# One transformer block on one core: the written-out orders of all five queues are replaced by new ones

## The chip, the core and the metric

The kernel runs on one core of a Trainium2 chip. A core has TensorE (PE: matrix products, with the weight loads shown as PEld), VectorE (DVE), ScalarE (ACT), GpSimd (POOL) and SyncE (SP), which here only issues transfers. Each engine takes its instructions in the order in which they are written and waits at semaphores for the others. The metric is the device time of one execution in microseconds, the median of several.

## The reference

```python
h = patches(x) @ W.T + b + pos_emb                 # 64 images, 16 tokens each, width 256
h = h + attention(layernorm(h))                    # 16 heads of 16, causal over 16 tokens
h = h + experts(layernorm(h))
# attention, per head: q_c = rms(W_UQ W_DQ x), k_c = rms(W_UK W_DKV x), v = W_UV W_DKV x
# q = [q_c, W_QR q_c], k = [k_c, W_KR x], softmax(q k / 4 + causal) v, then W_O
# experts: y_e = relu(x W1[e] + b1[e]) W2[e] + b2[e], e = 0..3, hidden width 1024
# u = sigmoid(x Wu + bu); the first ceil(4 u) terms, expert (s + i - 1) % 4 with weight u / i, are summed
```

The token count is 1024, the width 256. All is float32.

## The kernel before, in words

The 1024 tokens are eight groups of 128 (g = 0 to 7), tokens on the partitions. Each group passes the same steps. The names in brackets are the words of the order lists, and each word is one short function that waits for its inputs, issues its instructions and raises one semaphore.

- TensorE: `patch.g.c` (six chunks c; each is two matmuls in the profile), `hnt` (two transpositions of the normalised group), `proj` (projections), `keys` (transposes keys and queries, adds the rotary part), `scores` (33 small matmuls), `probs` (two transpositions), `context` (32 small ones), `x2t` (two transpositions of the second normalised group). `setup` and `setupv` multiply the attention weights once.
- VectorE: `resid` (L772), `stats` (L775 to L777), `norm` and `x2` (L787), `values` (transposes v, L802), `sums` (L795), `normqk` (L807 to L817), `softmax` (L835, L836), `context` (L844 to L847 and the second statistics), `logits` (L853), `x2t` (the low half of the transposed group, L859), `setupv` (L759), `setupw` (L763 to L768), `route`, `conditions`, `weights`.
- ScalarE: `hnt` (L561), `squares` (L565), `root`, `queries` (L579), `exp`, `probs`, `x2t` and others.
- GpSimd: `power` and `power2`, the inverse square root for `norm` and `x2` (L690).

Some steps may stand on more than one engine: the spread of the keys (`keys`, L648 on ScalarE, L826 on VectorE), the spread of the values (`values`, L591 on ScalarE, L699 on GpSimd).

The expert products are made in float32 by three rounded products: each weight piece and each hidden piece is split into a high half (the rounded number) and a low half (the rest). There are 12 weight matrices to load (m = 0 to 11, w1 and w2 in turn for six loads), four pieces of 256 KB each (q = 0 to 3). A piece i = 4m + q is transferred by `w.i` on SP into a ring of six buffers, its high half is made by `hi.m.q` (ScalarE L625 or GpSimd L710), its low half by `lo.m.q` (GpSimd L719 or VectorE L898). Both kinds are chained: `hi` of a piece waits for the `hi` before it, `lo` for the `lo` before it, whichever engine does them. `w.i` waits until the low half of piece i - 6 is done. `hi` of m = 4 and later waits until the matrix two loads before is no longer used.

The experts run in ten units n (an expert and two or four groups): `up.n.fc` (six matmuls, 256 or 512 wide) fills a bank, ScalarE makes `hidden.n.fc` (L637, L638), VectorE its low half `low.n.fc` (L903), TensorE takes it in `down.n.fc` (six or twelve matmuls), VectorE adds the sums with `mix.n` (L928). Units 0 and 2 (expert 0) and 1 and 3 (expert 1) have two groups; the attention of groups 2 to 7 is interleaved with units 0 to 5.

The patches of group g are loaded by SP (`x.g`), into the place of group g - 4. TensorE's matmuls all have line L366; transpositions have L406 (`hnt`), L428 and L432 (`keys`), L454 (`probs`), L472 (`x2t`). The order of all this is five lists of words, one for each engine. A loop reads them:

```python
for kind, *at in program(POOL_ORDER):
    if kind == "power":
        pool.wait_ge(stats_ready, at[0] + 1)
        rsqrt(at[0], std_ready)
    ...
    elif kind == "hi":
        split_hi(*at)
    elif kind == "lo":
        split_lo(*at)
```

Of the kernel before, what the change touches and what calls it, by code (L numbers as in the profile page):

```python
# [61 lines left out]
scores.3 probs.2 up.1.1 down.0.2 context.2 up.1.2 probs.3 hnt.5 down.0.3 up.1.3 down.0.4 context.3 x2t.2 up.1.4  # L62
down.0.5 up.1.5 down.0.6 up.1.6 proj.4 x2t.3 down.0.7 up.1.7 down.1.0 proj.5 up.2.0 down.1.1 up.2.1 down.1.2 up.2.2
down.1.3 up.2.3 down.1.4 up.2.4 down.1.5 keys.4 up.2.5 down.1.6 up.2.6 down.1.7 up.2.7 down.2.0 scores.4 hnt.6
keys.5 up.3.0 down.2.1 up.3.1 scores.5 down.2.2 probs.4 hnt.7 up.3.2 down.2.3 up.3.3 probs.5 context.4 down.2.4
up.3.4 context.5 down.2.5 up.3.5 down.2.6 up.3.6 down.2.7 up.3.7 x2t.4-5 down.3.0 up.4.0 down.3.1 up.4.1 proj.6-7
# [13 lines left out]
queries.3 exp.2 hidden.0.7 hidden.1.0 probs.2 hidden.1.1 exp.3 hidden.1.2 probs.3 hnt.5 hidden.1.3 x2t.2  # L80
hidden.1.4-6 x2t.3 sigmoid.1 values.4 hidden.1.7 squares.4 hidden.2.0 squares.5 hidden.2.1 root.4 hidden.2.2 root.5
hidden.2.3-4 queries.4 hidden.2.5 keys.4 hidden.2.6-7 hi.4.0-2 queries.5 exp.4 hidden.3.0-1 probs.4 exp.5 hidden.3.2
probs.5 hidden.3.3 hnt.6 hidden.3.4 hnt.7 hi.4.3 hidden.3.5-7 x2t.4-5 hidden.4.0-1 squares.6-7 hidden.4.2 root.6
# [959 lines left out]
```

## Time and profile before

| what | us |
|---|---|
| median of 3 runs | 254.39 (254.23 to 254.67) |
| the profiled execution | 254.25 |
| its span, first to last instruction | 252.2 |
| TensorE busy in it | 245.6 |
| VectorE, ScalarE, GpSimd busy | 163.6, 150.0, 85.4 |
| granted TensorE clock | 1.00 of full speed |

The span is what the trace covers; the 2.05 us by which the profiled execution is longer lie outside it. A busy time is the time in which an engine executes; a matmul is counted until its end in the pipeline, so that short waits between two of them can be hidden in it. In timelines a row gives the start, the length, the engine, the line, the operation and the tiles, and in brackets the idle time of the engine before it with what ended it.

### The profile page before, as it was taken

Reading aid. Unit: us, or ns where it says so; the run is one execution under the profiler, and the core shown is the slowest. Engines: PE = TensorE matmul, PEld = TensorE weight load, DVE = VectorE, ACT = ScalarE, POOL = GpSimd, SP = SyncE. Lnnn points to the kernel's source line nnn. Section 1 sums busy time; section 2 is a strip of 40 time slices with the busy share of each in tenths; the row PEclk is TensorE's granted clock in tenths of the full one; section 3 lists DMA queues with packets and bytes.
Section 4 is the critical chain, followed back from the end, with each engine's and each line's share of the span. In section 5 each row is a group of like instructions: output and inputs, shape, how many; then the busy total and the mean of one; then the engine's idle time right before and its main releaser. Section 6 shows DMA issues by size and latency. Waiting matters only on the chain.

```text
span 252.2 us, 5282 instructions
## 1 busy us (share of the span) xinstructions
PE 245.6 (97%) x2056; PEld 221.5 (88%) x2056; DVE 163.6 (65%) x386; ACT 150.0 (59%) x298; POOL 85.4 (34%) x92
## 2 busy tenths in 40 slices
...
DMA packets 13464, 19.02 MB, mean 75 GB/s; under 512 B 1136, under 2 KB 8960, under 8 KB 13440
## 3 DMA queue, kind: packets, MB, share of 16 engines
...
## 4 chain that ended last, share of the span: by engine, by line
PE 88%; DVE 3%; DMA 2%; SPq 2%; POOL 2%; ACT 1%; issue 1%; POOLq 0%; DVEq 0%; ACTq 0%
PE psum L366 84%; DMA raw<-w 2%; POOL w1l L719 2%; ACT w1h L625 1%; PE psum L406 1%; PE psum L454 1%; PE psum L428 1%; PE psum L432 1%; PE psum L472 1%; SPq L314 1%; SPq L336 0%; DVE nk L787 0%; DVE w1l L898 0%; SPq L343 0%; DVE x2t_l L859 0%
## 5 line engine op out<-in xcount | busy, mean ns | idle before, releaser
L637 ACT ACTIVATE hid_h<-psum,keep_sb 128x512 fp32r<-128x512 f32 (+1 forms) x80 | 48.5, 606 | 64.2 <-PE psum L366 59.2
L903 DVE TENSOR_TENSOR hid_l<-hid,hid_h 128x512 fp32r<-128x512 f32 (+1 forms) x80 | 49.9, 636 | 51.1 <-ACT hid L638 50.9
L366 PE MATMUL psum<-w2h,hid_h 128*128 128x256 f32 x256 | 73.3, 286 | 0.0
L366 PE MATMUL psum<-w2h,hid_l 128*128 128x256 f32 x256 | 72.4, 283 | 0.0
L366 PE MATMUL psum<-w2l,hid_h 128*128 128x256 f32 x256 | 72.4, 283 | 0.0
L366 PE MATMUL psum<-x2t_h,w1h 128*128 128x512 f32 (+1 forms) x160 | 57.3, 358 | 1.2 <-DVE x2t_l L859 1.2
L366 PE MATMUL psum<-x2t_l,w1h 128*128 128x512 f32 (+1 forms) x160 | 56.0, 350 | 0.0
L366 PE MATMUL psum<-x2t_h,w1l 128*128 128x512 f32 (+1 forms) x160 | 55.5, 347 | 0.0
L366 PEld LDWEIGHTS psum<-w2h,hid_h 128*128 128x128 f32 x256 | 48.9, 191 | 2.4
L366 PEld LDWEIGHTS psum<-w2l,hid_h 128*128 128x128 f32 x256 | 48.9, 191 | 1.7
L366 PEld LDWEIGHTS psum<-w2h,hid_l 128*128 128x128 f32 x256 | 48.9, 191 | 0.0
L638 ACT ACTIVATE hid<-psum,keep_sb 128x512 f32<-128x512 f32 (+1 forms) x80 | 48.3, 604 | 0.0
L366 PEld LDWEIGHTS psum<-x2t_h,w1h 128*128 128x128 f32 x160 | 30.4, 190 | 4.0 <-issue 1.5
L366 PEld LDWEIGHTS psum<-x2t_h,w1l 128*128 128x128 f32 x160 | 30.2, 189 | 4.2
L366 PEld LDWEIGHTS psum<-x2t_l,w1h 128*128 128x128 f32 x160 | 30.4, 190 | 2.0
L699 POOL TENSOR_SCALAR vs<-vt,keep_sb 128x256 f32<-128x256 f32 x24 | 23.6, 1005 | 13.9 <-DVE vt L802 13.7
L719 POOL TENSOR_TENSOR w2l<-raw,w2h 128x512 fp32r<-128x512 f32 x12 | 16.0, 1336 | 22.7 <-ACT w2h L625 19.7
L710 POOL CAST w1h<-raw 128x512 fp32r<-128x512 f32 x12 | 10.4, 865 | 32.7 <-issue 31.8
L690 POOL TENSOR_TENSOR rstd<-rstd,keep_sb 128x1 f32<-128x1 f32 x16 | 10.1, 634 | 32.9 <-DVE rstd L777 32.9
L719 POOL TENSOR_TENSOR w1l<-raw,w1h 128x512 fp32r<-128x512 f32 x12 | 15.9, 1328 | 11.3 <-ACT w1h L625 10.4
L928 DVE SCALAR_TENSOR_TENSOR acc<-psum,wmix,acc 128x256 f32<-128x256 f32 x32 | 13.7, 477 | 9.0 <-PE psum L366 9.0
L366 PE MATMUL psum<-head_sb,xt 128*128 128x256 f32 x72 | 17.9, 382 | 0.0
...
## 6 DMA issues: line engine op xcount, KB each, us to landing
...
```

What stands on the lines that cost most here:

```text
L314: sp.dma_start(xt[:, g % XR - 1, :, :], x[g]).then_inc(ld_x[g % XR], 16)
L366: return pe.matmul(o, a, b, start=first, stop=last, skip_group_check=not group)
L406: r = pe.transpose(hnt_bank(g)[:, c * P:(c + 1) * P], normed[:, g % 4, c * P:(c + 1) * P], ident)
L428: pe.matmul(keys_t(g)[:, c * P:(c + 1) * P], kbuf[:, g % 4, c * P:(c + 1) * P], ident, start=c == 0, stop=False, is_transpose=True, skip_g ...
L637: act.activation(hid_h[:, fc, 0:width], ps, ACT.Relu, bias=b1)
L638: act.activation(hid[:, k % HR, 0:width], ps, ACT.Relu, bias=b1).then_inc(hid_ready, 1)
L690: pool.tensor_tensor(r, r, kp("power"), ALU.pow).then_inc(ready, 1)
L699: r = pool.tensor_scalar(vs[:, g % 2, :, :, :, n, 0:HD].rearrange("p c j h d -> p (c j h) d"), vt[:, g % 2, :, :].rearrange("p c (x d) -> ...
L710: pool.tensor_copy(wslots(m)[0][:, q * 512:(q + 1) * 512], raw[:, i % RAW, :]).then_inc(wh_ready, 1)
L719: pool.tensor_tensor(lo[:, f], raw[:, i % RAW, :], hi[:, f].bitcast(F32), ALU.subtract).then_inc(wl_ready, 1)
L903: dve.tensor_tensor(hid_l[:, fc, 0:width], hid[:, k % HR, 0:width], hid_h[:, fc, 0:width].bitcast(F32), ALU.subtract).then_inc(hidl_ready, 1)
L928: r = dve.scalar_tensor_tensor(acc[:, g, :], l2_sums(n, j), wmix[:, g, e:e + 1], acc[:, g, :], ALU.mult, ALU.add)
```

## The change

The five order strings are replaced. No function, no buffer, no wait and no transfer is otherwise altered. Words change place within a list, and some `hi`, `lo`, `keys` and `values` change list, that is, engine: `lo` on GpSimd from 24 to 35 and on VectorE from 24 to 13; `hi` on GpSimd from 20 to 24 and on ScalarE from 28 to 24; `keys` on VectorE from 4 to 7 and on ScalarE from 4 to 1; `values` on GpSimd from 6 to 5 and on ScalarE from 2 to 3. On TensorE, steps of neighbouring groups (2 and 3, 4 and 5, 6 and 7) now stand next to each other or one expert step apart. The core of the diff:

```diff
 SP_ORDER = """
-w.0-5 x.4 w.6-7 x.5 w.8 x.6 w.9 x.7 w.10-11 b2 w.12-47
 """
 PE_ORDER = """
-patch.0.0-5 setup patch.1.0-1 setupv patch.1.2-5 hnt.0 patch.2.0-1 proj.0 patch.2.2 hnt.1 patch.2.3-4 proj.1
-patch.2.5 patch.3.0 keys.0 patch.3.1-5 scores.0 patch.4.0 keys.1 patch.4.1-5 probs.0 patch.5.0 hnt.2 patch.5.1-3
-hnt.3 scores.1 context.0 patch.5.4-5 probs.1 patch.6.0-3 context.1 x2t.0 patch.6.4-5 patch.7.0-4 proj.2 x2t.1
-patch.7.5 up.0.0 proj.3 up.0.1-2 keys.2 up.0.3-4 hnt.4 scores.2 up.0.5-6 keys.3 up.0.7 down.0.0 up.1.0 down.0.1
...
-down.3.2 up.4.2 down.3.3 up.4.3 down.3.4 up.4.4 down.3.5 up.4.5 keys.6 down.3.6 up.4.6 down.3.7 up.4.7 scores.6
-down.4.0 up.5.0 down.4.1 keys.7 probs.6 up.5.1 down.4.2 up.5.2 scores.7 down.4.3 context.6 probs.7 up.5.3 context.7
...
+patch.0.0-5 setup patch.1.0-1 setupv patch.1.2-5 hnt.0 patch.2.0-1 proj.0 patch.2.2-5 hnt.1 patch.3.0-3 proj.1
+keys.0 hnt.2 patch.3.4-5 patch.4.0 scores.0 patch.4.1-5 patch.5.0 keys.1 patch.5.1 probs.0 patch.5.2-4 scores.1
+context.0 patch.5.5 patch.6.0-1 probs.1 patch.6.2 hnt.3 patch.6.3-5 context.1 patch.7.0 proj.2 patch.7.1-5 x2t.0-1
+proj.3 up.0.0-2 keys.2 up.0.3-4 scores.2 hnt.4 up.0.5-6 keys.3 up.0.7 down.0.0 up.1.0 down.0.1 scores.3 probs.2
+up.1.1 down.0.2 up.1.2 probs.3 down.0.3 up.1.3 context.2-3 hnt.5 down.0.4 up.1.4 down.0.5 up.1.5 down.0.6 up.1.6
+down.0.7 x2t.2-3 up.1.7 down.1.0 proj.4 up.2.0 proj.5 down.1.1 up.2.1 down.1.2 up.2.2 down.1.3 up.2.3 keys.4
...
+up.4.5 down.3.6 up.4.6 down.3.7 proj.6-7 up.4.7 down.4.0 up.5.0 down.4.1 keys.6-7 up.5.1 scores.6 down.4.2 scores.7
+up.5.2 probs.6 down.4.3 probs.7 up.5.3 context.6-7 down.4.4 up.5.4 down.4.5 up.5.5 x2t.6 down.4.6 x2t.7 up.5.6
...
 ACT_ORDER = """
-hi.0.0-2 hnt.0 squares.0 hnt.1 root.0 squares.1 hi.0.3 hi.1.0 root.1 queries.0 values.1 hi.1.1-2 exp.0 queries.1
-keys.1 hnt.2 probs.0 hi.1.3 hi.2.0 exp.1 hi.2.1-2 probs.1 hi.2.3 hi.3.0 hnt.3 hi.3.1 x2t.0 hi.3.2 sigmoid.0
-squares.2 x2t.1 root.2 hidden.0.0 hi.3.3 squares.3 hidden.0.1-2 root.3 queries.2 hidden.0.3-4 hnt.4 hidden.0.5-6
...
+hnt.0 hi.0.1 squares.0 values.0 root.0 hnt.1 hi.0.3 hi.1.0-2 squares.1 queries.0 hnt.2 hi.1.3 root.1 values.1 exp.0
+queries.1 probs.0 hi.2.1 exp.1 probs.1 hnt.3 hi.3.0-3 squares.2 x2t.0-1 root.2 squares.3 hidden.0.0-2 queries.2
+root.3 hidden.0.3-4 hnt.4 hidden.0.5-6 queries.3 exp.2 hidden.0.7 hidden.1.0 probs.2 exp.3 hidden.1.1 probs.3
...
 DVE_ORDER = """
-position resid.0 stats.0 norm.0 setupv setupw resid.1 stats.1 norm.1 values.0 sums.0 normqk.0 values.1 sums.1
-resid.2 keys.0 normqk.1 resid.3 softmax.0 stats.2-3 norm.2 resid.4 stats.4 norm.3 softmax.1 context.0 resid.5
-logits.0 x2.0 lo.2.0 context.1 logits.1 resid.6 x2t.0 x2.1 norm.4 route.0 conditions.0 lo.2.1 values.2 sums.2 x2t.1
-resid.7 lo.2.2 normqk.2 values.3 low.0.0 sums.3 low.0.1 keys.2 low.0.2 normqk.3 low.0.3-4 lo.2.3 low.0.5 softmax.2
-low.0.6 keys.3 stats.5-6 low.0.7 softmax.3 stats.7 norm.5 context.2 logits.2 low.1.0 x2.2 low.1.1 context.3 logits.3
...
+position resid.0 stats.0 setupv norm.0 setupw resid.1 stats.1 lo.0.1 values.0 norm.1 sums.0 resid.2 stats.2 normqk.0
+norm.2 values.1 keys.0 sums.1 resid.3 softmax.0 normqk.1 resid.4 stats.3 keys.1 stats.4 norm.3 softmax.1 context.0
+resid.5 stats.5 resid.6 logits.0 context.1 x2.0 lo.3.0 x2.1 resid.7 sums.2 x2t.0-1 norm.4 values.2-3 normqk.2
+low.0.0-1 sums.3 keys.2 normqk.3 low.0.2-5 softmax.2 low.0.6 keys.3 lo.3.1 stats.6 softmax.3 low.0.7 low.1.0 stats.7
...
+lo.6.1 low.4.3-4 x2t.4-5 low.4.5 mix.3 low.4.6 values.6 sums.6 values.7 sums.7 normqk.6-7 low.4.7 low.5.0 keys.6
+lo.7.3 keys.7 softmax.6 low.5.1 softmax.7 low.5.2 context.6-7 x2.6 low.5.3-4 logits.6 x2.7 logits.7 route.2
...
 POOL_ORDER = """
-power.0 lo.0.0-2 power.1 values.0 lo.0.3 lo.1.0-1 power.2 lo.1.2 power.3-4 lo.1.3 power2.0-1 values.2-3 lo.3.0-3
-power.5-7 power2.2-3 values.5 lo.4.0-2 power2.4 lo.4.3 power2.5 hi.5.0-3 hi.6.0-2 values.6-7 hi.6.3 hi.7.0-3
-power2.6-7 hi.8.0-3 lo.9.0-3 hi.10.0 lo.10.0 hi.10.1 lo.10.1 hi.10.2 lo.10.2 hi.10.3 lo.10.3
+power.0 hi.0.0 lo.0.0 power.1 hi.0.2 lo.0.2 power.2 lo.0.3 lo.1.0-3 hi.2.0 lo.2.0 power.3-4 lo.2.1 hi.2.2-3 lo.2.2
+power.5 power2.0 lo.2.3 power2.1 values.2-3 lo.3.2 power.6 lo.3.3 power.7 power2.2-3 values.4-5 hi.4.0 lo.4.1
+hi.4.2-3 lo.4.2-3 hi.5.0 lo.5.0 hi.5.1 lo.5.1 hi.5.2 lo.5.2-3 power2.4-5 lo.6.2-3 hi.7.0-1 lo.7.0-1 values.6
+hi.7.2-3 lo.7.2 power2.6-7 lo.8.1 hi.9.0 lo.9.0 lo.9.2 hi.9.3 hi.10.0-3 lo.9.3 lo.10.0-3 hi.11.0 lo.11.0 hi.11.1
+hi.11.3 lo.11.2
```

## Rows read from the trace of the kernel before

**Rows 1.** The page: span, and busy time of each engine.

```profile
span 252.2 us, 5282 instructions
...
PE 245.6 (97%) x2056; PEld 221.5 (88%) x2056; DVE 163.6 (65%) x386; ACT 150.0 (59%) x298; POOL 85.4 (34%) x92
```

**Rows 2.** The list of waits, TensorE.

```profile
PE psum L406 <- DVE nk L787: 1.5, 1, 1.5
```

**Rows 3.** Timeline of TensorE: start, length, instructions, [idle before].

```profile
11.01 0.71 PE L366 MATMUL psum<-hnt,hid 128*128 128x128 f32 x4 [0.19 <-DVE hnt L759]
...
15.68 0.60 PE L366 MATMUL psum<-head_sb,xt 128*128 128x256 f32 x2
17.75 0.44 PE L406 MATMUL psum<-keep_sb,nk 128*128 128x128 f32 x2 [1.47 <-DVE nk L787]
...
21.94 2.32 PE L366 MATMUL psum<-head_sb,xt 128*128 128x256 f32 x10
24.10 0.27 PE L366 MATMUL psum<-causal_b,ident_b 128*128 128x256 bf16 x1
...
30.84 0.27 PE L366 MATMUL psum<-causal_b,ident_b 128*128 128x256 bf16 x1
...
40.71 0.60 PE L366 MATMUL psum<-head_sb,xt 128*128 128x256 f32 x2
42.48 0.36 PE L366 MATMUL psum<-x2t_h,w1h 128*128 128x256 f32 x1 [1.18 <-DVE x2t_l L859]
...
46.01 0.38 PE L428 MATMUL psum<-keep_sb,nk 128*128 128x128 f32 x2
```

**Rows 4.** Busy time by stretches of 10 us: PE, PEld, DVE, ACT, POOL.

```profile
40.00:50.00 10.00, 8.82 (x92) 7.77 (x92) 9.49 (x24) 8.83 (x21) 7.65 (x8) 1.00 0.18 54
50.00:60.00 10.00, 10.00 (x136) 9.41 (x136) 9.32 (x27) 8.39 (x20) 7.02 (x7) 1.00 0.40 133
```

**Rows 5.** Timeline of ScalarE, 11 to 15 us.

```profile
11.82 2.08 ACT L625 ACTIVATE w1h<-raw 128x512 fp32r<-128x512 f32 x3 [2.59 <-DMA raw<-w]
```

**Rows 6.** Timeline of GpSimd, 9 to 30 us.

```profile
12.53 4.20 POOL L719 TENSOR_TENSOR w1l<-raw,w1h 128x512 fp32r<-128x512 f32 x3 [2.36 <-ACT w1h L625]
...
27.26 1.27 POOL L719 TENSOR_TENSOR w2l<-raw,w2h 128x512 fp32r<-128x512 f32 x1
```

**Rows 7.** Timeline of VectorE, 9 to 47 us.

```profile
12.81 1.13 DVE L768 SCALAR_TENSOR_TENSOR wqk<-keep_sb 128x16 f32<-128x16 f32 x1
...
14.99 0.15 DVE L777 TENSOR_SCALAR rstd<-mv 128x1 f32<-128x1 f32 x1
...
27.32 1.35 DVE L787 TENSOR_SCALAR nk<-acc,mv,rstd 128x256 f32<-128x256 f32 x1
...
31.76 0.42 DVE L835 TENSOR_REDUCE mx<-psum 128x16 f32<-128x256 f32 x1 [1.50 <-PE psum L366]
...
44.43 0.58 DVE L817 TENSOR_TENSOR nk<-nk,wqk 128x256 f32<-128x256 f32 x1
```

**Rows 8.** Groups of VectorE, 9 to 46 us: busy us, mean ns, idle.

```profile
L787 DVE TENSOR_SCALAR nk<-acc,mv,rstd 128x256 f32<-128x256 f32 x7 | 3.7, 544 | 2.8 <-POOL rstd L690 2.8
...
L898 DVE TENSOR_TENSOR w1l<-raw,w1h 128x512 fp32r<-128x512 f32 x3 | 2.2, 749 | 0.0
...
L826 DVE TENSOR_TENSOR ks<-psum,keep_sb 128x1024 f32<-128x1024 f32 x1 | 1.2, 1225 | 0.1
```

**Rows 9.** Groups of GpSimd: busy us, mean ns, idle before them.

```profile
L699 POOL TENSOR_SCALAR vs<-vt,keep_sb 128x256 f32<-128x256 f32 x24 | 23.6, 1005 | 13.9 <-DVE vt L802 13.7 <-POOL vs L699 0.2
...
L710 POOL CAST w1h<-raw 128x512 fp32r<-128x512 f32 x12 | 10.4, 865 | 32.7 <-issue 31.8 <-POOL w1h L710 0.8 <-POOL w2h L710 0.2
```

**Rows 10.** Timeline of TensorE, 117.8 to 120 us.

```profile
117.86 0.28 PE L366 MATMUL psum<-w2h,hid_h 128*128 128x256 f32 x1
...
118.57 0.40 PE L366 MATMUL psum<-x2t_h,w1h 128*128 128x512 f32 x1
...
119.96 0.28 PE L366 MATMUL psum<-causal_b,ident_b 128*128 128x256 bf16 x1
```

More of the change, by code:

```diff
@@ L62 @@
[L62 to L66, printed above, removed]
@@ new lines @@
+proj.3 up.0.0-2 keys.2 up.0.3-4 scores.2 hnt.4 up.0.5-6 keys.3 up.0.7 down.0.0 up.1.0 down.0.1 scores.3 probs.2
+up.1.1 down.0.2 up.1.2 probs.3 down.0.3 up.1.3 context.2-3 hnt.5 down.0.4 up.1.4 down.0.5 up.1.5 down.0.6 up.1.6
+down.0.7 x2t.2-3 up.1.7 down.1.0 proj.4 up.2.0 proj.5 down.1.1 up.2.1 down.1.2 up.2.2 down.1.3 up.2.3 keys.4
+down.1.4 up.2.4 keys.5 down.1.5 scores.4 up.2.5 down.1.6 scores.5 up.2.6 down.1.7 up.2.7 probs.4-5 down.2.0 up.3.0
+hnt.6-7 down.2.1 up.3.1 down.2.2 up.3.2 down.2.3 up.3.3 down.2.4 up.3.4 down.2.5 up.3.5 down.2.6 up.3.6 context.4-5
@@ L75 @@
+down.6.5 up.7.5 down.6.6 up.7.6 down.6.7 up.7.7 down.7.0 up.8.0 down.7.1 up.8.1 down.7.2 up.8.2 down.7.3 up.8.3
+down.7.4 up.8.4 down.7.5 up.8.5 down.7.6 up.8.6 down.7.7 up.8.7 down.8.0 up.9.0 down.8.1 up.9.1 down.8.2 up.9.2
+down.8.3 up.9.3 down.8.4 up.9.4 down.8.5 up.9.5 down.8.6 up.9.6 down.8.7 up.9.7 down.9.0-7
 """
 ACT_ORDER = """
[L77 to L78 removed]
@@ L79 @@
-squares.2 x2t.1 root.2 hidden.0.0 hi.3.3 squares.3 hidden.0.1-2 root.3 queries.2 hidden.0.3-4 hnt.4 hidden.0.5-6
[L80 to L83, printed above, removed]
@@ new lines @@
+root.3 hidden.0.3-4 hnt.4 hidden.0.5-6 queries.3 exp.2 hidden.0.7 hidden.1.0 probs.2 exp.3 hidden.1.1 probs.3
+hidden.1.2-3 sigmoid.0 hnt.5 hidden.1.4-5 x2t.2-3 hidden.1.6-7 squares.4 hidden.2.0 root.4 squares.5 hidden.2.1-2
+root.5 hidden.2.3 queries.4 hidden.2.4 queries.5 keys.5 hidden.2.5 exp.4-5 hidden.2.6-7 hi.4.1 hidden.3.0 probs.4-5
+hidden.3.1-2 hnt.6 sigmoid.1 hidden.3.3 hnt.7 hidden.3.4-7 hidden.4.0 hi.5.3 hidden.4.1 hi.6.0 hidden.4.2 hi.6.1
+hidden.4.3 hi.6.2-3 hidden.4.4 x2t.4-5 hidden.4.5-6 squares.6-7 root.6-7 hidden.4.7 hidden.5.0 values.7 queries.6-7
```

30 lines of the change are left out of this document (13 added, 17 removed).

## The prediction

> **What bounds the kernel now.** The page comes first: TensorE is busy 245.6 of 252.2 us, VectorE 65%, ScalarE 59%, GpSimd 34% [rows 1]. TensorE's idle time is all that an order can win, 6.6 us with its start and the tail. The list of its waits has as its largest entry 1.5 us for VectorE's normalised rows (L406 <- L787, [rows 2]); the next, 1.2 us, is for the low half of a transposed group. The timeline of TensorE puts them at 17.75 and at 42.48 us and shows more than the idle figure: the single chunk of patch group 2 that starts at 15.68 lasts until 17.75, 2.07 us, where five chunks take 24.10 - 21.94 = 2.16 us, 0.43 each. The true loss is 1.64 us. Likewise the chunk that starts at 40.71 lasts 1.77 and loses 1.34: the idle shown is shorter than the loss by some 0.16 us, the end of a matmul that is still in the pipeline. A third wait, for VectorE's copy, stands at 11.01 with 0.19 of idle, so about 0.35 [rows 3]. All told 3.3 us lie open; the list has no wait of TensorE behind 42.48. The windows show that VectorE is nearly full just where this would be won, 9.49 and 9.32 of 10 us [rows 4].
>
> **Why the first wait exists.** The first expert piece is usable at 11.82 [rows 5]. GpSimd then takes three low halves in a row, 4.20 us from 12.53, and the inverse square root for group 1, whose input was ready at 15.14, stands behind them [rows 6, 7].
>
> **The change, part by part.** No instruction is added in sum; 48 high and 48 low halves, 8 key spreads and 8 value spreads only change engine. GpSimd's low halves go from 24 to 35, its high halves from 20 to 24, its values from 6 groups to 5; VectorE's low halves fall from 24 to 13, its key spreads rise from 4 to 7; ScalarE has 24 high halves for 28, 1 key spread for 4, 3 value groups for 2. What is off TensorE's path costs nothing as long as TensorE's own work covers it; the sum is therefore made of TensorE's waits.
>
> *First wait.* power.1 now stands behind one high half and one low half: 11.82 + 0.87 (the mean of GpSimd's casts, [rows 9]) + 0.1 + 1.40 = 14.2. It is free when VectorE delivers at 15.14 and ends near 15.7. norm.1 has lo.0.1 (0.75) and values.0 (0.44) ahead of it on VectorE [rows 8]: 15.14 + 1.2 + 0.4 = 16.7. TensorE has four chunks of group 2 before hnt.1 instead of one, and comes there at 15.68 + 3 x 0.43 + 0.43 = 17.4. The wait goes: -1.64.
>
> *setupv before norm.0* on VectorE: the copy no longer stands behind a normalisation that waits for GpSimd, -0.35. But proj.0 needs the weights of setupw, and their last small instruction stood 1.13 us, until 13.94, while the first of GpSimd's three low halves ran, a third of 4.20 us from 12.53 [rows 6, 7]. GpSimd is as busy then in the new order, so proj.0 (1.31 us, begun at 14.37 to end at 15.68) can begin near 14.1: I take -0.30.
>
> *The new orders of hnt.2, keys.0 and scores.* keys.0 follows proj.1 at once. TensorE would come to it near 20.4 (14.1, two projections of 1.31, eight chunks, a transposition of 0.22), VectorE's chain norm.1, sums.0, resid.2, stats.2, normqk.0 is about 3.9 us from 16.4, so 20.3. There is no slack, and GpSimd now runs halves without pause. The price of a collision is in the trace: norm at 27.32 took 1.35 us beside a low half at 27.26 that ended at 28.53, against 0.41 for its six equals (7 x 0.544 less 1.35, over 6): 0.94 [rows 6 to 8]. Two of the three instructions at risk (norm.1, the last of normqk.0, norm.2) give 0 to 1.9; I take +0.8. Up to scores.1 the new order has one chunk more and hnt.3 less, +0.21, so scores.1 starts at 30.84 + 0.21 - 1.64 - 0.30 + 0.8 = 29.9 (29.1 to 31.0).
>
> The collisions are what the Trainium skill, "SBUF — State Buffer", section "SBUF: two separate sides", describes: GpSimd and a VectorE instruction with two SBUF inputs (or in a two-port mode) hold a shared port pair exclusively, for the whole instruction. The trace agrees for the pair at 27.3. By the rule every low half moved to GpSimd is a 1.3 us lock on the engine that is nearly full, which speaks against this change; the rival below prices it.
>
> *The second wait.* From softmax.1 to the end of normqk.2 VectorE took 31.76 to 45.01, 13.25 us [rows 7]. In the new order this stretch drops two low halves (1.4), logits.1 (0.4), and route.0 with conditions.0 (0.55), and adds stats.5 (0.75) and values.3 (0.35): 12.0 us. It begins 0.92 after scores.1 starts, as before (31.76 - 30.84): 30.8 + 12.0 = 42.8, plus collisions. GpSimd has about five halves in it (lo.2.0, lo.2.1, hi.2.2, hi.2.3, lo.2.2) against one before; none of them may matter or four may (3.8 us); I take 1.2: 44.1. TensorE itself needs from scores.1 to keys.2 the old 46.01 - 30.84 = 15.17, less the 1.34 waited, plus hnt.3, less a chunk: 13.6, so 43.5. keys.2 starts near 44.1 against 46.01: 1.9 won. up.0.0, three steps earlier (2.2 us), has its x2t.1 about 2.8 us before normqk.2 ends, and waits little.
>
> *What is given back.* (1) VectorE is then only about 1 us ahead while TensorE is 1.9 ahead, and VectorE's 40 to 60 us are full [rows 4]; scores.2, scores.3 and the transpositions of probabilities follow its keys and softmaxes. I take +0.4, between nothing and 0.9. (2) The expert stream is interrupted by attention 27 times instead of 26; the first matmul pair after an interruption is about 0.1 us wider: +0.1. (3) scores.7. High halves of load 3's second matrix may start only when down.3.7 has ended, right before proj.6. GpSimd then does hi.7.0-1, lo.7.0-1, values.6, hi.7.2-3, lo.7.2: 4 x 0.87 + 3 x 1.4 + 4 x 1.0 [rows 9] with the gaps of 0.1 = 12.2, then VectorE lo.7.3 and keys.7, 1.9: 14.1 to 14.3. TensorE comes to scores.7 after two projections (2.54), up.4.7 and 5.0 and 5.1 (1.39 each), down.4.0, 4.1, 4.2 (twice the 0.71 of a two-group one, 1.43 each), keys of two groups, scores.6 and two changes of kind: 13.7 [rows 10]. Between no wait and 1.0; I take +0.3.
>
> Sum: the profiled execution is 254.25 us, its span 252.2 and 2.05 around it. -1.9 + 0.4 + 0.1 + 0.3 = -1.1: 253.15. The median of the runs is 0.14 above the profiled one, so 253.2 is forecast.
>
> **Rivals.** *All of it arrives.* TensorE reaches keys.2 without waiting, 3.3 us early less a switch and little else: 251.5 to 252.2. For it: after 42.48 the old order has no gap at all in 200 us, so orders of this kind can fit the durations. Against it: VectorE at 9.5 of 10.
>
> *No change that can be told.* The start is won, and VectorE's queue from 44 to 60 us takes it back: (1) above is not 0.4 but the whole lead of TensorE over VectorE, and (3) costs its 1.0. 1.9 - 0.9 - 0.1 - 1.0 leaves 0.1, 254.1. For it: VectorE does more key spreads, 1.22 us each [rows 8].
>
> *Slower: the port.* Collisions with GpSimd between 16 and 45 us. With three in front of scores.1 it starts at 31.0, softmax.1 at 32.0, and with three more on the stretch of 12.0 (2.8) normqk.2 ends at 46.8: keys.2 0.8 later than now, with scores.7's wait and the switch together +1.9, or +0.5 with an easy scores.7: 254.8 to 256.1, 255.4 in the middle. It decides from the point where VectorE loses more than about 4.0 us in all in 16 to 45 us to GpSimd; in the present trace the visible ones there (13.9 and 27.3) cost 1.9. For it: about four more GpSimd halves there. Against it: GpSimd's values.0, 3.7 us, leave this stretch.
>
> **How the numbers follow.** A measurement here tells 0.2%, 0.5 us, from no change. My forecast 0.47 (its own range 252.4 to 253.8), all of it arriving 0.15, no change 0.19, slower 0.19. Faster by over 0.5 us is all of the first two, 0.62, less 0.02 for the forecast's edge: 0.60; within it 0.21; slower 0.19. The range 251.7 to 255.2 leaves out the best tenth of the good case and the upper half of the slow one, and holds 8 in 10.
>
> **What would show it.** In the new profile: no idle of TensorE before hnt.1 near 17.4; power.1 on GpSimd at 15.2; keys.0 within 20.4 to 21.5; up.0.0 between 41.3 and 43 with proj.3 already done; keys.2 near 44.1; GpSimd busy some 12 us more in all; a gap of TensorE under 1 us before scores.7. If VectorE's normalisations between 16 and 32 us last 1.3 us, the port rival holds. The forecast is wrong if the DMA of a late patch group (x.5 or x.7, moved by one or two pieces on the queue of SP, where each may wait for a low half) lands after TensorE wants it: x.5 is now ahead of the two pieces that it stood behind, x.4 ahead of one, x.7 behind one more.

## The result and the profile after

The changed kernel takes 252.30 us (median of 4 runs, 252.15 to 252.58) against 254.53 (254.23 to 254.69) for the kernel before on the same chip, 0.9915 of it with a 95% interval of 0.9901 to 0.9929: 0.85% faster. The forecast was 253.2. The profiled execution, the slowest of the four (252.58), has a span of 250.5 us. Its page and its list of TensorE's waits, beside [rows 1, 2]:

```profile
PE 245.6 (98%) x2056; PEld 222.4 (89%) x2056; DVE 166.8 (67%) x378; ACT 145.6 (58%) x286; POOL 96.7 (39%) x103
```

```profile
PE psum L366 <- DVE vt L934: 1.2, 1, 1.2
PE psum L366 <- ACT hid L638: 0.4, 1, 0.4
PE psum L366 <- ACT qs L579: 0.3, 1, 0.3
PE psum L428 <- DVE nk L817: 0.3, 1, 0.3
PE psum L406 <- DVE nk L787: 0.2, 1, 0.2
```

TensorE is as busy as before, to the tenth, so the change is one of idle time. The wait of 1.5 us at L406 is down to 0.2; the first entry, 1.2 us, ends at the very start, before the first product. TensorE's timeline at the places of [rows 3]:

```profile
11.14 0.61 PE L366 MATMUL psum<-hnt,hid 128*128 128x128 f32 x4
...
17.43 0.38 PE L406 MATMUL psum<-keep_sb,nk 128*128 128x128 f32 x2
...
21.14 0.44 PE L428 MATMUL psum<-keep_sb,nk 128*128 128x128 f32 x2 [0.28 <-DVE nk L817]
...
22.42 0.44 PE L406 MATMUL psum<-keep_sb,nk 128*128 128x128 f32 x2 [0.19 <-DVE nk L787]
...
30.29 0.27 PE L366 MATMUL psum<-causal_b,ident_b 128*128 128x256 bf16 x1
...
39.83 0.85 PE L472 MATMUL psum<-keep_sb,nk 128*128 128x128 f32 x4
...
41.97 0.36 PE L366 MATMUL psum<-x2t_h,w1h 128*128 128x256 f32 x1
...
44.83 0.38 PE L428 MATMUL psum<-keep_sb,nk 128*128 128x128 f32 x2
```

hnt.1 (17.43) starts without idle time. In its place stand two shorter waits, at keys.0 (21.14) and hnt.2 (22.42). keys.2 starts at 44.83 instead of 46.01. What VectorE and GpSimd did there:

```profile
16.28 0.62 DVE L787 TENSOR_SCALAR nk<-acc,mv,rstd 128x256 f32<-128x256 f32 x1
...
19.89 1.19 DVE L817 TENSOR_TENSOR nk<-nk,wqk 128x256 f32<-128x256 f32 x1
21.00 1.36 DVE L787 TENSOR_SCALAR nk<-acc,mv,rstd 128x256 f32<-128x256 f32 x1
...
36.81 1.26 DVE L847 TENSOR_TENSOR acc<-acc,nk 128x256 f32<-128x256 f32 x1
...
39.78 0.40 DVE L787 TENSOR_SCALAR nk<-acc,mv,rstd 128x256 f32<-128x256 f32 x1
```

```profile
15.24 0.95 POOL L690 TENSOR_TENSOR rstd<-rstd,keep_sb 128x1 f32<-128x1 f32 x1 [1.31 <-DVE rstd L777]
...
19.52 1.28 POOL L719 TENSOR_TENSOR w1l<-raw,w1h 128x512 fp32r<-128x512 f32 x1
20.95 5.53 POOL L719 TENSOR_TENSOR w2l<-raw,w2h 128x512 fp32r<-128x512 f32 x4
...
36.52 1.27 POOL L719 TENSOR_TENSOR w1l<-raw,w1h 128x512 fp32r<-128x512 f32 x1
```

Three VectorE instructions that take 0.4 us when alone took 1.19, 1.36 and 1.26, each beside a low half of GpSimd (19.52, 20.95, 36.52): the end of normqk.0, norm.2, and the addition of context.1. GpSimd was busy 96.7 us instead of 85.4.

One summary serves for all that follows. The start differs between executions of one kernel: the first row of TensorE (twelve matmuls of patch group 0) took 3.04 us in the profile before, 3.58 in the one after and up to 3.97 later, so times are counted from the start of setupv (11.01 before, 11.14 after). From the start of the last step of unit 5, up.5.7, to the end of TensorE's last product every kernel took 103.30 us. The last two columns are read from one profiled execution of each kernel. Each ratio is to the kernel before as measured beside it (medians 254.31 to 254.53). The rest, in us:

| kernel | median | ratio to before, 95% interval | setupv to keys.2 | keys.2 to up.5.7 |
|---|---|---|---|---|
| before | 254.53 | | 34.99 | 100.28 |
| changed | 252.30 | 0.9915, 0.9901 to 0.9929 | 33.69 | 99.77 |
| e1 (of before) | 254.40 | 1.0003, 0.9993 to 1.0014 | 34.97 | 100.28 |
| e5 (of before) | 254.32 | 1.0002, 0.9993 to 1.0011 | 35.17 | 100.28 |
| e3 (of before) | 256.45 | 1.0095, 1.0072 to 1.0118 | 35.00 | 103.74 |
| e2 (of changed) | 253.56 | 0.9971, 0.9961 to 0.9980 | 33.74 | 100.74 |
| e8 (of changed) | 256.75 | 1.0081, 1.0063 to 1.0099 | 38.22 | 99.74 |
| e4 (of changed) | 252.69 | 0.9935, 0.9922 to 0.9949 | 33.93 | 99.78 |
| e6 (of changed) | 252.59 | 0.9930, 0.9917 to 0.9943 | 33.48 | 99.75 |
| e7 (of changed) | 252.40 | 0.9924, 0.9911 to 0.9936 | 33.67 | 99.39 |
| e9 (changed again) | 252.57 | 0.9919, 0.9903 to 0.9935 | 33.69 | 99.75 |
| e10 (of changed) | 252.39 | 0.9916, 0.9902 to 0.9931 | 33.85 | 99.77 |
| e11 (of changed) | 251.71 | 0.9887, 0.9871 to 0.9902 | 32.75 | 99.65 |
| e12 (of changed) | 251.47 | 0.9877, 0.9861 to 0.9894 | 32.73 | 99.74 |

Changed against before: 1.30 us won up to keys.2 and 0.51 behind it. Ahead of setupv another 0.36: from the products of setup (7.77 before, 8.26 after) to setupv it took 3.24 and then 2.88 us. That is 2.2 in all, less the late start of 0.5 in this execution the 1.7 between the spans. The two profiled executions of the changed kernel (second row and e9) agree within 0.02 us in both columns, so the columns tell apart what the medians can't. In two rows, e3 and e8, the profiled execution also had a lower granted clock for some us, which is taken up there.

### The profile page after: what moved, and what is told of

Same layout as the page of the kernel before. It is cut to its first block, busy times and chain, and to the rows that moved or that the text cites. A ratio compares the mean times of both kernels' runs of the same rounds, so it can differ in the third digit from the quotient of the medians.

```text
span 250.5 us, 5275 instructions
## 1 busy us (share of the span) xinstructions
PE 245.6 (98%) x2056; PEld 222.4 (89%) x2056; DVE 166.8 (67%) x378; ACT 145.6 (58%) x286; POOL 96.7 (39%) x103
## 3 DMA queue, kind: packets, MB, share of 16 engines
HBM read 17.64 MB, written 1.05 MB: 75 GB/s over the span
## 4 chain that ended last, share of the span: by engine, by line
PE 90%; POOL 3%; DVE 2%; ACT 2%; issue 2%; POOLq 0%; ACTq 0%
PE psum L366 87%; POOL vs L699 2%; PE psum L406 1%; PE psum L472 1%; PE psum L454 1%; POOL w2l L719 1%; ACT vs L591 1%; DVE nk L787 1%; ACT L571 0%; DVE nk L817 0%; PE psum L432 0%; PE psum L428 0%; ACT qs L579 0%; POOL w2h L710 0%; ACT nk L565 0%
## 5 line engine op out<-in xcount | busy, mean ns | idle before, releaser
L903 DVE TENSOR_TENSOR hid_l<-hid,hid_h 128x512 fp32r<-128x512 f32 (+1 forms) x80 | 54.3, 687 | 50.6 <-ACT hid L638 50.2
L719 POOL TENSOR_TENSOR w1l<-raw,w1h 128x512 fp32r<-128x512 f32 x17 | 23.4, 1379 | 38.1 <-DVE w1l L898 37.0
L719 POOL TENSOR_TENSOR w2l<-raw,w2h 128x512 fp32r<-128x512 f32 x18 | 23.7, 1314 | 5.4 <-DVE w2l L898 3.0
L699 POOL TENSOR_SCALAR vs<-vt,keep_sb 128x256 f32<-128x256 f32 x20 | 20.0, 1019 | 8.0 <-DVE vt L802 7.6
L710 POOL CAST w2h<-raw 128x512 fp32r<-128x512 f32 x12 | 9.0, 754 | 30.5 <-PE psum L366 17.2
L928 DVE SCALAR_TENSOR_TENSOR acc<-psum,wmix,acc 128x256 f32<-128x256 f32 x32 | 13.6, 476 | 9.2 <-PE psum L366 9.2
## 6 DMA issues: line engine op xcount, KB each, us to landing
raw<-w SPq DMA_DIRECT2D x48, 256.0 KB, 2.8
hid<-first SPq DMA_DIRECT2D x1, 256.0 KB, 4.5
```

The lines of the kernel that those rows point to most:

```text
L699: r = pool.tensor_scalar(vs[:, g % 2, :, :, :, n, 0:HD].rearrange("p c j h d -> p (c j h) d"), vt[:, g % 2, :, :].rearrange("p c (x d) -> ...
L710: pool.tensor_copy(wslots(m)[0][:, q * 512:(q + 1) * 512], raw[:, i % RAW, :]).then_inc(wh_ready, 1)
L719: pool.tensor_tensor(lo[:, f], raw[:, i % RAW, :], hi[:, f].bitcast(F32), ALU.subtract).then_inc(wl_ready, 1)
L903: dve.tensor_tensor(hid_l[:, fc, 0:width], hid[:, k % HR, 0:width], hid_h[:, fc, 0:width].bitcast(F32), ALU.subtract).then_inc(hidl_ready, 1)
L928: r = dve.scalar_tensor_tensor(acc[:, g, :], l2_sums(n, j), wmix[:, g, e:e + 1], acc[:, g, :], ALU.mult, ALU.add)
```

## Experiments: the first wait

**e1, of the kernel before.** POOL_ORDER: power.1 no longer stands behind three low halves.

```diff
-power.0 lo.0.0-2 power.1 values.0 lo.0.3
+power.0 lo.0.0 power.1 lo.0.1-2 values.0 lo.0.3
```

> The kernel before with one word moved: on GpSimd power.1 stands behind lo.0.0 instead of behind lo.0.2, nothing else. My theory: the first wait of TensorE was made by that place alone, so its 1.64 us before hnt.1 goes nearly whole (idle there below 0.2), and since both TensorE's and VectorE's chains behind it start earlier, most of it reaches the end: 252.9 to 253.4 us, 1.1 to 1.6 below the kernel before. Rival (the second wait decides): the idle before up.0.0 grows from 1.18 to about 2.8 us, because VectorE's chain up to x2t.1 is the bound, and the time stays within 0.4 us of before.

Measured: 1.0003 of before. VectorE's norm.1, and GpSimd beside it:

```profile
15.65 1.35 DVE L787 TENSOR_SCALAR nk<-acc,mv,rstd 128x256 f32<-128x256 f32 x1 [0.67 <-POOL rstd L690]
```

```profile
15.59 2.69 POOL L719 TENSOR_TENSOR w1l<-raw,w1h 128x512 fp32r<-128x512 f32 x2
```

power.1 was in time, but GpSimd went from it straight into lo.0.1, and norm.1 took 1.35 us instead of 0.4. hnt.1 started at 17.06, which counted from setupv is 0.49 earlier; at hnt.2 0.09 of it was left, at keys.2 nothing. The theory was wrong. The rival's time came, its mechanism didn't: up.0.0 came 31.44 us from setupv, as before (31.47), and the idle time before it did not grow.

**e5, of the kernel before.** The same, with values.0 between power.1 and the low halves, so that none of them can run beside norm.1.

```diff
-power.0 lo.0.0-2 power.1 values.0 lo.0.3
+power.0 lo.0.0 power.1 values.0 lo.0.1-2 lo.0.3
```

> The kernel before with power.1 behind lo.0.0 as in the first experiment, but with values.0 between it and lo.0.1: GpSimd then has nothing that it could start while norm.1 runs, since values.0 waits for the transposition behind norm.1. Theory (a low half directly behind power on GpSimd takes the port before the normalisation that power has released): norm.1 takes 0.41 us instead of 1.35, hnt.1 follows without idle, 1.4 to 1.6 us earlier than in the kernel before. How much reaches the end: if the start alone is what counts, 1.0 us or more (253.3 or less); if VectorE's and GpSimd's later queue is the bound up to up.0.0, under 0.4 us, as in the first experiment. I now hold the second. Rival on the port: norm.1 stays at 1.3 us, so its length has another cause.

```profile
15.78 0.41 DVE L787 TENSOR_SCALAR nk<-acc,mv,rstd 128x256 f32<-128x256 f32 x1 [0.67 <-POOL rstd L690]
...
27.78 1.34 DVE L787 TENSOR_SCALAR nk<-acc,mv,rstd 128x256 f32<-128x256 f32 x1 [1.91 <-POOL rstd L690]
```

```profile
20.27 4.12 POOL L719 TENSOR_TENSOR w1l<-raw,w1h 128x512 fp32r<-128x512 f32 x3
24.53 2.69 POOL L719 TENSOR_TENSOR w2l<-raw,w2h 128x512 fp32r<-128x512 f32 x2
27.18 0.57 POOL L690 TENSOR_TENSOR rstd<-rstd,keep_sb 128x1 f32<-128x1 f32 x1
```

```profile
29.18 0.44 PE L406 MATMUL psum<-keep_sb,nk 128*128 128x128 f32 x2 [1.42 <-DVE nk L787]
```

norm.1 took 0.41 us, hnt.1 started at 16.25 and the whole wait of [rows 3] was gone, with the steps to keys.1 (23.92) 1.5 us earlier. Then hnt.2 waited 1.42: power.2 (27.18) stood behind five low halves on GpSimd, and norm.2 behind it took 1.34. The time is that of the kernel before. The first wait was real, and to remove it alone is worth nothing: the next step of the same chain, late by the same low halves, takes the win.

**e8, of the changed kernel.** Is it GpSimd's low halves that make VectorE's instructions three times as long? lo.0.3 and lo.1.0 go from GpSimd to VectorE.

```diff
 POOL: -power.2 lo.0.3 lo.1.0-3
       +power.2 lo.1.1-3
 DVE:  -sums.1 resid.3 softmax.0 normqk.1
       +sums.1 resid.3 lo.0.3 softmax.0 normqk.1 lo.1.0
```

> The changed kernel with lo.0.3 and lo.1.0 moved from GpSimd to VectorE, behind resid.3 and behind normqk.1. Theory of the port: with no GpSimd low half there, the last instruction of normqk.0 (1.19 us now) and norm.2 (1.36 us) take 0.42 and 0.41; TensorE's waits at keys.0 and hnt.2, 0.86 us together, go, and scores.0 starts 0.8 us earlier. VectorE has 1.4 us more to do before keys.1, so by scores.1 at most 0.3 of it is left, and the time stays within 0.3 us of the changed kernel. Rival: the two instructions stay long, and the cause is not GpSimd.

```profile
19.97 0.41 DVE L816 TENSOR_TENSOR nk<-nk,wqk 128x256 f32<-128x256 f32 x1
20.31 0.41 DVE L786 TENSOR_SCALAR nk<-acc,mv,rstd 128x256 f32<-128x256 f32 x1
```

```profile
35.77 0.44 PE L453 MATMUL psum<-keep_sb,nk 128*128 128x128 f32 x2 [3.22 <-ACT nk L597]
```

```profile
36.00:38.00 2.00, 2.00 (x10) 1.63 (x9) 1.86 (x6) 1.67 (x5) 1.87 (x3) 0.68 0.50 137
38.00:40.00 2.00, 2.00 (x28) 1.26 (x30) 1.13 (x5) 1.82 (x3) 1.56 (x4) 0.50 0.27 96
```

The end of normqk.0 (19.97) and norm.2 (20.31) took 0.41 us each instead of 1.19 and 1.36, keys.0 and hnt.2 waited for nothing, and hnt.2 started at 21.64, 0.61 earlier than in the changed kernel counted from setupv (10.97 and 11.14). So it is shown, by their removal, that GpSimd's low halves make the two instructions long. But `lo` is chained, GpSimd stood idle for 7.87 us until VectorE had done its two, everything behind moved back (power.3 and power.4 to 33.47), and TensorE waited 3.22 us for the softmax of group 1. In the two rows of stretches behind it (columns: stretch, PE, PEld, DVE, ACT, POOL, granted clock) the clock is 0.68 in the mean and then 0.50, the lower of its two levels, 1.2 GHz and not 2.4; by 40 to 42 us it is back at 0.97. Four of the six executions of e8, the profiled one among them, have a mean clock of 0.992 or 0.993 and a span of 254.9 us; the two with 1.00 have 253.9 and 253.7. So the stall itself cost some 3.4 us, and in four executions the clock another 1.1. The expectation (within 0.3 us of the changed kernel) was missed by this chain of low halves, not by the collision.

## Experiments: the stretch from 36 to 45 us

**e4, of the changed kernel.** power2.1 next to power2.0, and the low half lo.3.0 taken from between x2.0 and x2.1.

```diff
 POOL: -power2.0 lo.2.3 power2.1
       +power2.0-1 lo.2.3
 DVE:  -context.1 x2.0 lo.3.0 x2.1   ...   keys.2 normqk.3
       +context.1 x2.0-1             ...   keys.2 lo.3.0 normqk.3
```

> The changed kernel with two low halves taken off VectorE's way to keys.2: lo.2.3 on GpSimd goes behind power2.1 (it held context.1's addition, 1.26 instead of 0.43 us), lo.3.0 on VectorE goes from between x2.0 and x2.1 to behind keys.2. Theory: VectorE is the bound from scores.1 to keys.2, its chain gets 0.83 + 0.68 us shorter, the waits before x2t.0, x2t.1 and up.0.2 (0.27 + 0.27 + 0.5) shrink by 0.6 to 1.0, and the time falls by 0.5 to 1.0 us below the changed kernel, 251.3 to 251.8 us. Rival (the full queue behind it takes it back): VectorE's work from 42 to 57 us is the same, a wait appears before scores.2, scores.3 or a later up, and the time falls by less than 0.25 us.

```profile
36.92 0.42 DVE L846 TENSOR_TENSOR acc<-acc,nk 128x256 f32<-128x256 f32 x1
...
38.98 1.35 DVE L786 TENSOR_SCALAR nk<-acc,mv,rstd 128x256 f32<-128x256 f32 x1 [0.44 <-POOL rstd L689]
```

The addition (36.92) was free, and lo.2.3, now started at 38.91, met x2.1 (38.98, 1.35 us) instead. The collision moved; setupv to keys.2 became 0.24 longer instead of 0.6 to 1.0 shorter.

**e6, of the changed kernel.** As e4, but values.2 stands between power2.1 and lo.2.3 on GpSimd, and lo.3.0 stands later, beside lo.3.1.

```diff
 POOL: -power2.0 lo.2.3 power2.1 values.2-3
       +power2.0-1 values.2 lo.2.3 values.3
 DVE:  -context.1 x2.0 lo.3.0 x2.1   ...   keys.3 lo.3.1
       +context.1 x2.0-1             ...   keys.3 lo.3.0-1
```

> The changed kernel with VectorE's way to x2t.1 cleared in earnest: lo.2.3 goes behind values.2 on GpSimd (behind power2.1 it only took the port from x2.1 instead of from context.1's addition), lo.3.0 goes behind keys.3 on VectorE. Theory: context.1's addition takes 0.43 and x2.1 0.41, x2t.0 and x2t.1 follow without the 0.27 each, TensorE is 0.5 to 0.8 us earlier at keys.2, and the ratio to the kernel before falls from 0.9915 to 0.989. Rival: ScalarE's table load and hidden.0.0 are the next bound at up.0.2, whose wait grows by what x2t saves; then TensorE gains under 0.2 us.

All of the chain was free now: addition 0.42, x2.0 and x2.1 0.41 each, x2.1 0.92 earlier counted from setupv (39.78 - 11.14 against 39.25 - 11.53). Only 0.21 of it reached keys.2, since TensorE had its patches to do first: it came to x2t.0 as far behind setupv as in the changed kernel (40.22 - 11.53 = 39.83 - 11.14), now without waiting there. Behind x2t.1 it then waited for VectorE's resid.7, which proj.3 needs and which itself waits for the last patch chunk; 0.33 went there. Neither text was right: the 0.5 to 0.8 of the theory didn't come, and the wait before up.0.2, which the rival let grow, shrank from 0.52 to 0.39.

**e9, e10, of the changed kernel.** e9 is the changed kernel itself. In e10 TensorE alone is altered, so that keys.0 and hnt.2 stand further back and patch chunks fill the place; by scores.1 it has done two chunks more.

```diff
-proj.1 keys.0 hnt.2 patch.3.4-5 patch.4.0 scores.0 patch.4.1-5 patch.5.0 keys.1 patch.5.1 probs.0 patch.5.2-4
-scores.1 context.0 patch.5.5 patch.6.0-1 probs.1 patch.6.2 hnt.3 patch.6.3-5 context.1 patch.7.0 proj.2 patch.7.1-5
+proj.1 patch.3.4-5 keys.0 patch.4.0-2 hnt.2 scores.0 patch.4.3-5 patch.5.0-2 keys.1 patch.5.3 probs.0 patch.5.4-5
+patch.6.0 scores.1 context.0 patch.6.1-3 probs.1 patch.6.4 hnt.3 patch.6.5 context.1 patch.7.0-1 proj.2 patch.7.2-5
```

> The changed kernel once more, on the chip on which the next two run, so that they can be read against it and not only against the kernel before. Expected by every theory: 252.2 to 252.6, 0.991 to 0.993 of the kernel before, span 250.2 to 250.7, waits of 0.45 and 0.41 at keys.0 and hnt.2, keys.2 about 1.2 before its 46.01 in the kernel before.

> The changed kernel with six of TensorE's patch chunks drawn ahead, one or two in each of the places where TensorE stood waiting for the normalisation of stages 1 and 2, and no other engine touched. Theory (what counts early on is the chain of VectorE, GpSimd and ScalarE that leads to x2t.0 and x2t.1, and TensorE only waits for it in one place or another): the waits of 0.45 and 0.41 at keys.0 and hnt.2 go, proj.3 or the pair x2t.0 and x2t.1 waits as much longer, since x2.0 (38.85) and x2.1 (39.78) come when they came; keys.2 within 0.2 of the changed kernel, time 252.2 to 252.6. Rival (each idle stretch of TensorE counts by itself): 0.8 is won, keys.2 at about 44.0, time 251.5.

```profile
40.41 0.44 PE L472 MATMUL psum<-keep_sb,nk 128*128 128x128 f32 x2 [0.49 <-DVE nk L787]
```

The two waits were gone, and x2t.0 and x2t.1 (the row is that of x2t.1) waited as much longer for x2.0 and x2.1. setupv to keys.2 grew by 0.16; the theory held, and the rival's 0.8 did not come.

**e11, e12, of the changed kernel.** e12 is e6 and e10 together. e11 has besides the order of e7 (below) and hidden.0.0 ahead of squares.3 on ScalarE.

> The changed kernel with four corrections at once: low halves taken off GpSimd beside the additions and low halves of stages 0 and 1 of x2 (values.2 drawn ahead of lo.2.3, lo.3.0 later on VectorE), queries.6 ahead of values.7 on ScalarE, six patch chunks drawn ahead on TensorE, and hidden.0.0 drawn ahead of squares.3 on ScalarE. Theory (the chain and TensorE's fill both bound, so that only together do they pay): keys.2 1.0 before the changed kernel's 44.83, and 0.3 to 0.4 more at scores.6; time 250.9 to 251.5, 0.987 of the kernel before. Rival (the chain of VectorE and ScalarE still sets x2t.0 and x2t.1 where it did): under 0.4 is won, 252.0 or more.

> The changed kernel with only two of the last version's four corrections, the two that each gained nothing or 0.2 alone: the low halves taken off GpSimd beside the additions of stages 0 and 1 (on VectorE and GpSimd), and the six patch chunks drawn ahead (on TensorE). Measured from setupv, so that the start's variation drops out, keys.2 came 33.69 later in the changed kernel, 33.48 with the first correction alone, 33.85 with the second alone, 32.75 with all four. Theory (the two bound each other, each paying only when the other is made as well): 32.7 to 32.9 for the two together, gain 0.8 or more where the sum of the two alone gives 0.05; the wait at the end of up.5.1 (0.57) stays, since the order of ScalarE there is the changed kernel's; time 251.6 to 252.0. Rival (the other two, hidden.0.0 drawn ahead above all, gave it): 33.4 or more from setupv to keys.2, time 252.3.

VectorE and TensorE in e12:

```profile
37.93 0.40 DVE L787 TENSOR_SCALAR nk<-acc,mv,rstd 128x256 f32<-128x256 f32 x1
38.77 0.41 DVE L787 TENSOR_SCALAR nk<-acc,mv,rstd 128x256 f32<-128x256 f32 x1 [0.44 <-POOL rstd L690]
```

```profile
38.92 0.76 PE L472 MATMUL psum<-keep_sb,nk 128*128 128x128 f32 x4
...
43.82 0.38 PE L428 MATMUL psum<-keep_sb,nk 128*128 128x128 f32 x2
```

x2.0 ends before the patches do (38.92), x2.1 at 39.18, just ahead of the second transposition of the pair, and keys.2 comes 32.73 us from setupv. Alone the two gave +0.21 and -0.16; together they gave 0.96. The sum of the parts would have been 0.05. Both beat the changed kernel: against e9, on the same chip, e11 is 0.86 us faster, and e12 is 0.9877 of before, the best here. e11 and e12 can't be told apart by time. What e7's order won alone (0.38, below) is 0.12 in e11's second column: with hidden.0.0 drawn ahead, scores.2 waits for VectorE's keys.2, and up.0.4 before it lasts 1.09 instead of 0.85 us.

## Experiments: behind keys.2

**e2, of the changed kernel.** The three pairs of neighbouring contexts are parted again.

```diff
-up.1.3 context.2-3 hnt.5 down.0.4     ...  context.4-5 down.2.7            ...  context.6-7 down.4.4
+up.1.3 context.2 down.0.4 context.3 hnt.5 ... context.4 down.2.7 context.5 ...  context.6 down.4.4 context.7
```

> The changed kernel with the three pairs context.2-3, 4-5 and 6-7 taken apart on TensorE by one down step each. Theory: two contexts side by side take 0.50 + 0.59 us where two separate ones take 2 x 0.61, and one expert step more pays 0.08 for coming after another kind of matmul, so each pair is worth 0.21 us and the time rises by 0.6 us over the changed kernel, with no new idle of TensorE; half of the 1.25 us that TensorE needed less behind keys.2. Rival: the order among neighbours is worth nothing in itself (the shorter records are only shown so), and the time stays within 0.15 us of the changed kernel.

The changed kernel's contexts 4 and 5, and then context.4 of e2, each with the expert matmul before and the two behind:

```profile
94.47 0.28 PE L366 MATMUL psum<-x2t_h,w1l 128*128 128x256 f32 x1
94.69 1.16 PE L366 MATMUL psum<-vs,ps 128*32 128x68 f32 x64
...
96.01 0.28 PE L366 MATMUL psum<-w2l,hid_h 128*128 128x256 f32 x1
```

```profile
94.95 0.28 PE L366 MATMUL psum<-x2t_h,w1l 128*128 128x256 f32 x1
95.16 0.68 PE L366 MATMUL psum<-vs,ps 128*32 128x68 f32 x32
...
96.00 0.28 PE L366 MATMUL psum<-w2l,hid_h 128*128 128x256 f32 x1
```

Experts' matmuls follow each other by 0.12 us. From the start of the one before to the second behind, a pair takes 96.01 - 94.47 = 1.54, a single context 96.00 - 94.95 = 1.05. Beyond the two matmuls (0.24) that is 1.30 against 2 x 0.81 = 1.62: 0.32 for each pair, 0.96 for three. The second column grew by 0.97. This is shown; the 0.21 for a pair and 0.6 in all of the theory were too small. 0.13 of the 0.32 is that the two contexts themselves are shorter side by side (1.09 us against 2 x 0.61), the rest is the expert steps around one more interruption.

**e3, of the kernel before.** Contexts 4 and 5, and 6 and 7, are joined at the place of the later one.

```diff
-context.4 down.2.4 up.3.4 context.5 down.2.5   ...   context.6 probs.7 up.5.3 context.7 down.4.4
+down.2.4 up.3.4 context.4-5 down.2.5           ...   probs.7 up.5.3 context.6-7 down.4.4
```

> The kernel before with context.4 put beside context.5 and context.6 beside context.7, the expert steps between them moved ahead. Theory: 2 x 0.21 = 0.4 us below the kernel before, without a new wait, since the probabilities of both were long ready. Rival: context.4 and context.6 come later by one or two expert steps (1.5 and 3 us), x2t.4 and x2t.6 wait for VectorE, and nothing is won or 0.5 us is lost.

The two contexts became shorter as in the changed kernel, but waits came at x2t.4 and x2t.5, for VectorE's normalisations, whose queue now stood behind contexts that came later:

```profile
100.54 0.44 PE L472 MATMUL psum<-keep_sb,nk 128*128 128x128 f32 x2 [1.13 <-DVE nk L787]
101.33 0.44 PE L472 MATMUL psum<-keep_sb,nk 128*128 128x128 f32 x2 [0.35 <-DVE nk L787]
```

Besides, the addition of context.5 took 1.30 us on VectorE (97.59) beside a low half of GpSimd (97.32), 0.42 before. In the profiled execution the clock fell behind these waits (columns as above):

```profile
104.00:108.00 4.00, 4.00 (x17) 3.44 (x17) 4.00 (x8) 1.29 (x3) 1.85 (x3) 0.69 0.22 66
```

3.5 us were lost in this execution, 2.1 in the median. Two of the six executions, this one among them, have a mean clock of 0.993 and a span of 256.0 and 256.1 us; the other four have 0.999 or 1.00 and 254.0 to 254.6. So the waits cost some 2 us, and the clock, where it fell, another 1.6. Here, where no other engine's order was altered with it, side by side lost time; in the changed kernel it paid (e2).

**e7, of the changed kernel.** ScalarE takes queries.6 ahead of values.7.

```diff
-hidden.5.0 values.7 queries.6-7
+hidden.5.0 queries.6 values.7 queries.7
```

> The changed kernel with one word moved: on ScalarE queries.6 stands before values.7, not behind it. Theory: TensorE's wait before scores.6 (0.48 us over a plain step, 0.3 shown as idle) is made by ScalarE, which waits for GpSimd's values.6 before values.7; it goes, scores.7 then meets keys.7 with 0.1 us of wait, and 0.3 to 0.4 us are won, ratio to the kernel before 0.990. Rival: the wait reappears whole at scores.7, which depends on GpSimd's lo.7.2 by way of VectorE's lo.7.3 and keys.7, and nothing is won.

It answers to these rows of the changed kernel, of ScalarE, GpSimd and TensorE:

```profile
122.59 1.72 ACT L591 ACTIVATE vs<-vt,keep_sb 128x256 f32<-128x256 f32 x4 [1.09 <-POOL vs L699]
124.21 1.53 ACT L579 ACTIVATE qs<-psum,keep_sb 128x256 f32<-128x256 f32 x4
```

```profile
118.08 4.40 POOL L699 TENSOR_SCALAR vs<-vt,keep_sb 128x256 f32<-128x256 f32 x4
```

```profile
125.07 0.28 PE L366 MATMUL psum<-causal_b,ident_b 128*128 128x256 bf16 x1 [0.32 <-ACT qs L579]
...
127.40 0.28 PE L366 MATMUL psum<-causal_b,ident_b 128*128 128x256 bf16 x1
```

values.7 could start only when GpSimd's values.6 (118.08, 4.40 us) had ended, queries.6 stood behind it, and scores.6 (125.07) waited for it: up.5.1 before it lasted 1.95 us, in e7 1.48, so 0.47 us were lost at that place. In e7 this wait was gone, down.4.2 (before scores.7) became 0.20 longer, since scores.7 now waited for VectorE's keys.7, and the second column fell by 0.38. The median (252.40) doesn't show it; the trace does.

## Why the prediction was right

The direction, the mechanism of the first part and the time (0.9 us off, inside its range) were right. One group of terms, what is given back behind keys.2, was wrong by 1.3 us; the win up to keys.2 was wrong by 0.2 the other way. The sum also has two slips of 0.1: 30.8 + 12.0 + 1.2 is 44.0 and not 44.1, and 253.15 + 0.14 is 253.3 and not 253.2.

*First wait, -1.64.* Nearly as forecast: power.1 began at 15.24 (15.2 forecast) but took 0.95 us and ended at 16.19 (15.7), norm.1 ended at 16.90 (16.7), hnt.1 came at 17.43 (17.4) without waiting. e5 shows that the mechanism is the one named. What the prediction didn't see is that this term by itself is worth 0 (e1, e5): the -1.64 could be entered only because the other orders changed as well.

*setupv, -0.30.* It is hidden in this profile by the late start: the products of setup began 0.48 later than before (8.26, 7.77), setupv 0.13 later and proj.0 0.03 later (14.40, 14.37). So 0.36 was won at setupv, the wait of [rows 3], and 0.1 more up to proj.0: 0.46 where 0.30 was forecast.

*Collisions at keys.0 and hnt.2, +0.8.* Measured 0.45 + 0.41 = 0.86 of lost time, from two collisions of 0.78 and 0.95 (19.89, 21.00); of the three at risk norm.1 lost only 0.2 (0.62 us), beside a cast. scores.1 began at 30.29 where 29.9 was forecast, inside 29.1 to 31.0; without the late start of this execution it is 29.8. That VectorE loses to GpSimd's low halves at such places is shown by e8 and e5: in e8, with GpSimd silent, both instructions took 0.41. That the cause is a shared port which one engine holds for a whole instruction is what the Trainium skill ("SBUF — State Buffer", section "SBUF: two separate sides") says; the trace agrees with it, but no run here tells a port from another cause.

*Second wait, keys.2 at 44.1.* It was 44.83: the term of -1.9 measured -1.18, and -1.66 without the late start, so its size was off by only 0.2. That is in part luck. VectorE's part was right (normqk.2 ended at 44.24, 44.1 forecast), but keys.2 came 0.59 later and waited for TensorE's own queue, which the prediction had there at 43.5: from scores.1 to keys.2 TensorE took 14.54 us and not 13.6. 0.39 of the difference went at x2t.0 and x2t.1, to waits for VectorE's x2.1 and resid.7, and 0.52 before up.0.2. What the prediction priced at nothing was ScalarE: "up.0.0 ... waits little" was right, but hidden.0.0 stood behind the load of a table (41.12, 1.28 us), root.2 and squares.3, and up.0.2 (44.00) waited 0.52 for its bank until hidden.0.0 had ended:

```profile
41.12 1.28 ACT L571 ACT_TABLE_LOAD   x1
...
43.48 0.48 ACT L638 ACTIVATE hid<-psum,keep_sb 128x256 f32<-128x256 f32 x1
```

The wait stood in e12 as well, 0.49 (0.38 in e11, where hidden.0.0 was drawn ahead); what it is worth by itself wasn't tried.

*Given back, +0.4 for VectorE, +0.1 for interruptions, +0.3 for scores.7.* Together +0.8; measured -0.51. This is the step that failed, and nearly all of the 0.9 us by which the time was missed: -1.66 - 0.51 = -2.2 for the forecast's -1.1. scores.2 and scores.3 didn't wait, for all of VectorE's 9.40 and 9.16 busy us in 40 to 50 and 50 to 60. The term for interruptions counted places where the expert stream is broken and not what stands in them: the three pairs of contexts side by side save 0.32 each (e2), 0.96 in all, which was not in the sum. scores.7 came without a wait (127.40), because TensorE had already lost 0.47 one step earlier, at scores.6, by ScalarE. The chain itself was sized nearly right: keys.7 on VectorE ended at 126.98, 13.8 us behind down.3.7, where 14.1 to 14.3 was forecast (GpSimd's four casts took 0.61, 1.16, 0.61 and 0.61, not 0.87 each):

```profile
125.77 1.21 DVE L826 TENSOR_TENSOR ks<-psum,keep_sb 128x1024 f32<-128x1024 f32 x1
```

TensorE took 14.2 there, its 13.7 and the 0.47; without the latter (e7) scores.7 waited 0.20, near the 0.3 forecast. -0.96 for the pairs and +0.47 for the wait at scores.6 make -0.49 of the -0.51, so all the rest comes to nothing in sum: neighbouring probs and x2t steps are 0.37 shorter, and 27 interruptions stand behind keys.2 for 25. These were not tried by themselves.

*The rivals.* 252.30 lies between two of the prediction's ranges, 0.1 below the forecast's own (252.4 to 253.8) and 0.1 above that of "all of it arrives" (251.5 to 252.2), which had no pairs of contexts in its sum either. "No change" didn't hold: VectorE took nothing back behind 44 us. The port rival held in its mechanism, with three collisions that cost VectorE about 2.6 us in all (0.78, 0.95, 0.84) and some 0.5 beside casts (16.28, 26.77, 32.76), below its threshold of 4.0. No wait of TensorE in the list is for a transfer, so the moved patch loads, named as a sign of being wrong, played no part.
